# Building the first two blocks of expert 0 from the tokens of chunks 0 to 4 in a fused attention and mixture-of-experts kernel

**Profiler page.** The page is one execution under the profiler, slowest core; times in us unless marked ns, Lnnn a source line. Parts: engine busy times, 40 slices in busy tenths (PEclk is TensorE's granted clock), DMA queues, the critical chain, the costliest instruction groups (busy, mean ns, idle before and its releaser), DMA issues.

```text
span 414.2 us, 9189 instructions
## 1 busy us (share of the span) xinstructions
PE 382.6 (92%) x3271; PEld 347.8 (84%) x3272; DVE 273.6 (66%) x606; ACT 206.6 (50%) x436; POOL 152.7 (37%) x137
## 2 busy tenths in 40 slices
PE   6999999999996875999999999999999999999970
PEld 6777777778774764999999999999999999999960
DVE  4799889779678684674684776754684774663430
ACT  3765776775673410444644545443554635534330
POOL 4000000000012003265555575555565564755553
PEclk9999999999999998899999999999999999999995
DMA  5801011011060301038246265283137254333332
GB/s 168 304 2 53 2 51 51 0 51 51 0 203 2 107 2 54 26 55 219 48 87 179 46 171 98 46 216 58 24 64 214 48 136 120 59 56 58 56 62 29
DMA packets 29198, 33.94 MB, mean 82 GB/s; under 512 B 5926, under 2 KB 23280, under 8 KB 29168
## 3 DMA queue, kind: packets, MB, share of 16 engines
q0 software_dynamic: 9888, 13.39, 18.9%
q1 hardware_dynamic: 17296, 19.08, 13.7%
q10 hardware_dynamic: 1984, 1.08, 0.9%
HBM read 23.33 MB, written 10.95 MB: 83 GB/s over the span
## 4 chain that ended last, share of the span: by engine, by line
PE 83%; DVE 6%; issue 3%; ACT 3%; DMA 2%; POOL 1%; POOLq 1%; DVEq 0%; ACTq 0%
PE pS L1344 7%; PE pS L1346 6%; PE pS L1345 6%; PE pVY L1379 5%; PE pQG L1344 5%; PE pQG L1345 5%; PE pQG L1346 5%; PE pVY L1380 5%; PE pVY L1381 5%; PE pS L1115 4%; PE pVY L1064 3%; PE pX L1366 3%; PE pQG L1069 2%; PE pO L1183 2%; PE pX L1218 2%
## 5 line engine op out<-in xcount | busy, mean ns | idle before, releaser
L328 POOL DMA_INDIRECT out_dram<-ybuf,idx_s x50 | 84.9, 1699 | 61.7 <-ACT ybuf L568 49.7
L316 POOL DMA_INDIRECT xg<-token_rows,idx_g x56 | 58.8, 1050 | 72.7 <-DVE idx_g L949 35.5
L1344 PE MATMUL pS<-xhi,whi 128*128 128x256 f32 x200 | 60.1, 301 | 2.4 <-DVE xlo L981 2.4
L1379 PE MATMUL pVY<-whi,hhi 128*128 128x256 f32 x200 | 59.1, 296 | 0.6 <-DVE hlo L1006 0.6
L1346 PE MATMUL pS<-xhi,wlo 128*128 128x256 f32 x200 | 57.5, 287 | 0.0
L1345 PE MATMUL pS<-xlo,whi 128*128 128x256 f32 x200 | 57.3, 286 | 0.0
L1344 PE MATMUL pQG<-xhi,whi 128*128 128x256 f32 x200 | 56.5, 283 | 0.0
L1380 PE MATMUL pVY<-wlo,hhi 128*128 128x256 f32 x200 | 56.4, 282 | 0.0
L1381 PE MATMUL pVY<-whi,hlo 128*128 128x256 f32 x200 | 56.3, 282 | 0.0
L1345 PE MATMUL pQG<-xlo,whi 128*128 128x256 f32 x200 | 56.3, 282 | 0.0
L1346 PE MATMUL pQG<-xhi,wlo 128*128 128x256 f32 x200 | 56.2, 281 | 0.0
(11 more groups left out here) (227 smaller groups left out, 875.9 us busy)
## 6 DMA issues: line engine op xcount, KB each, us to landing
raw<-in_L_ffn_gate_w_dram SPq DMA_DIRECT2D x8, 512.0 KB, 3.9
raw<-in_L_ffn_up_w_dram SPq DMA_DIRECT2D x8, 512.0 KB, 5.2
raw<-in_L_ffn_down_w_dram SPq DMA_DIRECT2D x8, 512.0 KB, 6.2
out_dram<-x SPq DMA_DIRECT2D x7, 256.0 KB, 2.1
token_rows<-x2n SPq DMA_DIRECT2D x7, 256.0 KB, 2.2
xs<-in_L_attn_x_dram SPq DMA_DIRECT2D x2, 768.0 KB, 7.0
xg<-token_rows,idx_g POOLq DMA_INDIRECT x56, 2.8
out_dram<-ybuf,idx_s POOLq DMA_INDIRECT x50, 3.9
```

The lines of the kernel that those rows point to most:

```text
L316: e.indirect_dma_start(out=xg[:, u, :], out_offset=None, in_=rows[:, :], in_offset=bass.IndirectOffsetOnAxis(ap=idx_g[:, u:u + 1], axis=0) ...
L328: e.indirect_dma_start(out=sums[:, :], out_offset=bass.IndirectOffsetOnAxis(ap=idx_s[:, u:u + 1], axis=0), in_=ybuf[:, u * D:(u + 1) * D], ...
L1344: e.matmul(out_c, whi[q][:, w], xhi[:, x], start=(k == 0), stop=False)
L1379: e.matmul(y, hhi[h][:, x], whi[q][:, w], start=opens, stop=False, skip_group_check=True)
```

**Timings so far.**

| what | before |
|---|---|
| time, median of 3 (lowest to highest) | 415.22 us (414.85 to 417.3) |
| the profiled execution: its time, its span | 415.95 us, 414.2 us |
| busy: PE, VectorE, ScalarE, GpSimd | 382.6, 273.6, 206.6, 152.7 us |
| chain that ended last: PE, VectorE, ScalarE, DMA | 83%, 6%, 3%, 2% |
| mean granted TensorE clock | 0.979 of full speed |

**Reference program.**

```python
x = x + attn(layernorm(x), Wq, Wk, Wkg1, Wkg2, bkg2, Wv, Wg, bg, Wo)   # chunks of 128, a state from chunk to chunk
h = layernorm(x).reshape(-1, 256)                      # 2048 tokens
probs = softmax(h @ router_w.T)                        # 8 experts
w = top_p_weights(probs, 0.9)                          # largest first, until their sum exceeds 0.9
out = 0
for e in range(8):
    out = out + (silu(h @ gate_w[e].T) * (h @ up_w[e].T)) @ down_w[e].T * w[:, e:e + 1]
x = x + out
```

**Change tried.** Expert 0 gets a list of its own for its first 512 slots (`EARLY` = 4 tiles of 128), from chunks 0 to 4 (1280 tokens) alone. Step 6 decides for these tokens whether expert 0 is kept and stores the weights; step 7 counts them, builds the list and gathers block 0; block 1 follows. Where they are fewer than 512, `gap` moves the slots of the later tokens up to 512, and the slots between stay dummies. Their gate and up products stand inside step 7 and the routing, and those of down behind them; the pair's first two blocks of the loop are left out for expert 0. The weights of experts 0 and 1 are both split in steps 2 to 5, expert 1 is loaded from step 1 on, and the counting of the slots of chunks 0 to 4 for all experts comes after the routing products of step 7. The prefix sum of the block counts becomes one scan.

```diff
@@ sync
-            e.wait_ge(S["wlo_d"], 3)
-            load_expert(1)
+            e.wait_ge(S["early_wts_d"], 2)
+            store_weights(route_parts[0], "early_wts_st")
...
+            e.wait_ge(S["early_wts_st"], 16 * NB)
+            e.wait_ge(S["gathered"], 64)
             for part, c in enumerate(route_parts):
                 e.wait_ge(S["wts_d"], part + 1)
...
+                store_weights(c, "w_st")
@@ gpsimd
+            e.wait_ge(S["early_wts_st"], 16 * NB)
+            e.wait_ge(S["zrow_st"], 16 * (1 + 3 * NB))
+            e.wait_ge(S["xn_st"], 16 * early.stop // NB)
+            gather(0)
             e.wait_ge(S["rank_d"], 3)
...
+            gather(1)
...
+            gather(2)
+            gather(3)
             scatter(0, first=True)
@@ scalar
-            for m in range(3):
-                act_step(2 + m, True, True, True, split=(0, 0, m))
-            act_step(NCH - 3, True, True, True)
+            act_step(2, True, True, True, splits=((0, 0, 0),))
+            act_step(3, True, True, True, splits=((0, 0, 1), (0, 0, 2)))
+            act_step(4, True, True, True, splits=((1, 1, 0), (1, 1, 1)))
+            act_step(5, True, True, True, splits=((1, 1, 2),))
@@ vector, early_places
+                e.scalar_tensor_tensor(slot_i[:, 0, c], keep[:, 0, c], -float(4 * TOK), pEarlySlot[:, c], ALU.mult, ALU.add).then_inc(S["early_slot_d"], 1)
+                e.tensor_scalar(gap[:], pEarlySlot[:, c.stop:c.stop + 1], float(EARLY * P), float(EARLY * P), ALU.min, ALU.subtract).then_inc(S["gap_d"], 1)
...
@@ vector, vec_step, last step
                     gate_argument()
+                    early_places()
                     silu()
-                    route_keep(0)
+                    write_early_list()
+                    next_gather(0, 1)
                     gate_out()
+                    route_compare(0, ALU.is_gt)
                     residual(prv, pVY)
                     residual(n, pQK)
                     normalise2(prv)
-                    route_slots(0)
-                    route_places(0)
                     normalise2(n)
-                    e.wait_ge(S["slot_parts_d"], 2)
+                    early_weights(0)
+                    next_gather(1, 1, early=True)
+                    block_weights(0, 0, True)
+                    e.wait_ge(S["xhi_d"], 1)
+                    e.tensor_tensor(flat_of(xnT_lo), pEarlyX[:], flat_of(xnT_hi).bitcast(F32), ALU.subtract).then_inc(S["xlo_d"], 1)
+                    route_keep(0)
                     take_logits(prv)
-                    mark_columns(0, route_parts[0].start, route_parts[0].stop)
                     take_logits(n)
@@ vector, after the last step
             route_shift(1)
+            route_slots(0)
+            route_places(0)
             route_probs(1)
...
             route_keep(1)
+            vec_x(1)
+            early_weights(1)
             route_slots(1)
...
+            vec_hid(0, 0)
             write_list(0, 0)
-            next_gather(0, 1)
+            next_gather(2, 2, early=True)
+            vec_hid(0, 1)
+            vec_hid_low(0, 0)
...
+            write_list(1, second)
+            take(2)
+            next_gather(3, 3)
...
@@ tensor, count_kept
+                    e.matmul(pSlot[:, 0, c.stop:], gap_scale[:], gap[:].broadcast_to([P, NT + 1 - c.stop]), start=False, stop=False, skip_group_check=True)
@@ tensor, pe_step, last step
                     from_state()
+                    e.wait_ge(S["lg_d"], n - 1)
+                    count_early()
...
                     variance()
+                    build_early_list()
...
                     project_out(n, pQK)
-                    count_kept(0)
                     keep_clock(4)
                     e.wait_ge(S["out_log_d"], n + 1)
                     turn_x2(prv)
+                    turn_early(0, pEarlyX)
+                    e.wait_ge(S["lists_d"], 1)
                     route(prv)
                     turn_x2(n)
-                    keep_clock(3)
+                    e.wait_ge(S["xlo_d"], 1)
+                    first_hidden(pG[0], 0, 0, None, (0,))
                     route(n)
+                    count_kept(0)
+                    first_hidden(pG[0], 0, 0, "g_ps0", (1,))
+                    first_hidden(pU[0], 1, 0, "u_ps0")
+                    e.wait_ge(S["x2_d"], two(n))
+                    first_hidden(pG[1], 0, 1, "g_ps1")
+                    first_hidden(pU[1], 1, 1, None, (0,))
+                    turn_early(1, pXT)
@@ tensor, after the last step
-            keep_clock(12)
+            keep_clock(2, pVY)
             count_kept(1)
-            keep_clock(10)
+            first_hidden(pU[1], 1, 1, "u_ps1", (1,))
+            e.wait_ge(S["xlo_d"], 2)
+            gate_half(1, 0, 0, False)
             build_list(0)
-            keep_clock(18)
+            gate_half(1, 0, 1, False)
+            up_half(1, 0, 0, False)
+            down_half(0, 0, 0, "y_half_ps")
+            up_half(1, 0, 1, False)
+            down_half(0, 0, 1, "y_tile_ps")
+            build_list(1)
+            turn_x(2)
+            e.wait_ge(S["y_tile_d"], 1)
+            down_half(1, 0, 0, "y_half_ps")
...
-                    pe_block(b0, q, 1 - q, first and q == 0, ei + 1 if more or q == 0 else None)
-                    pe_block(b0 + 1, q, q, False)
+                    if not (first and q == 0):
+                        pe_block(b0, q, 1 - q, False, ei + 1 if more or q == 0 else None)
+                        pe_block(b0 + 1, q, q, False)
```

More of the change, by code:

```diff
@@ L221, in _ @@
             e.dma_start(rows[TOK:TOK + P, :], zrow[:]).then_inc(S["zrow_st"], 16)
+            for b in range(NB):
+                for n in range(route_parts[0].stop // NB, NCH):
+                    e.dma_start(token_rows[b, n * P:(n + 1) * P, :], zrow[:]).then_inc(S["zrow_st"], 16)
             def store_x2(n):
@@ L227, in store_rows, with store_weights @@
                 e.wait_ge(S["x2n_d"], NB * n + NB)
+                if n == route_parts[0].stop // NB:
+                    e.wait_ge(S["zrow_st"], 16 * (1 + 3 * NB))
                 e.dma_start(token_rows[:, bass.ds(n * P, P), 0:D].rearrange("b p d -> p b d"), x2n_of(n)[:]).then_inc(S["xn_st"], 16)
-            with e.Fori(0, NCH - 2) as n:
+            def store_weights(c, done):
+                for b in range(NB):
+                    e.dma_start(rows[b * T:(b + 1) * T, D:ROW].rearrange("(n p) c -> p n c", p=P)[:, c.start // NB:c.stop // NB],
+                                wts[:, c].rearrange("p (n b) c -> p n b c", b=NB)[:, :, b]).then_inc(S[done], 16)
+            for n in range(NCH - 2):
                 store_x2(n)
                 store_rows(n)
-            e.wait_ge(S["wlo_d"], 3)
-            load_expert(1)
+                if n == 1:
+                    e.wait_ge(S["wlo_d"], 1)
+                    load_part(1, 0)
+                elif n == 2:
+                    e.wait_ge(S["wlo_d"], 3)
+                    load_part(1, 1)
+                    load_part(1, 2)
+                elif n == 4:
+                    e.wait_ge(S["wlo_d"], 6)
+                    load_expert(2)
+            e.wait_ge(S["early_wts_d"], 2)
+            store_weights(route_parts[0], "early_wts_st")
             store_x2(NCH - 2)
@@ L237, in _ @@
             store_rows(NCH - 1)
+            e.wait_ge(S["early_wts_st"], 16 * NB)
+            e.wait_ge(S["gathered"], 64)
             for part, c in enumerate(route_parts):
                 e.wait_ge(S["wts_d"], part + 1)
[L241 to L245, removed]
+                store_weights(c, "w_st")
+            with e.Fori(3, E) as ei:
                 e.wait_ge(S["wlo_d"], 3 * ei)
                 load_expert(ei)
-            e.wait_ge(S["starts_d"], 2)
+            e.wait_ge(S["starts_d"], 1)
             n_blocks = e.value_load(starts[0:1, E:E + 1], min_val=MINB * E, max_val=MAXB * E)
@@ L317, in gather @@
                                          in_offset=bass.IndirectOffsetOnAxis(ap=idx_g[:, u:u + 1], axis=0)).then_inc(S["gathered"], 16)
+            e.wait_ge(S["early_wts_st"], 16 * NB)
+            e.wait_ge(S["zrow_st"], 16 * (1 + 3 * NB))
+            e.wait_ge(S["xn_st"], 16 * early.stop // NB)
+            gather(0)
+            e.wait_ge(S["rank_d"], 3)
+            e.tensor_tensor(ranks_before[:, early], ranks_before[:, early], ties[:, early], ALU.add).then_inc(S["rank_d"], 1)
+            e.wait_ge(S["rank_d"], 4)
+            e.tensor_tensor(ranks_before[:, early], ranks_before[:, early], other, ALU.mult).then_inc(S["rank_d"], 1)
+            gather(1)
+            e.sem_inc(S["scatter_turn"], 1)
+            e.wait_ge(S["w_st"], 16 * NB * len(route_parts))
+            e.wait_ge(S["x2_st"], 16 * NCH)
+            e.wait_ge(S["xn_st"], 16 * NCH)
             def scatter(b, first=False):
@@ L330, in scatter @@
                                          bounds_check=TOK - 1, oob_is_err=False).then_inc(S["scattered"], 16)
-            for b in range(AHEAD + 1):
-                gather(b)
```

(183 more changed lines are left out.)

227 lines of the change are left out of this document (93 added, 134 removed).

**Predicted.** TensorE was taken to bound the kernel from block 2 on, the routing chain before it. Likeliest sum: 415.2 - 13 (earlier block 2) + 9.5 (one more block) = 411.7; predicted 411.5 us, range 401 to 416.5.

**After the run.** Change in run time: -2.6%.

The changed kernel takes 404.5 us (median of 4, 404.25 to 404.75) against 415.04 us for the kernel before beside it: 0.974 of its time, with an interval of 0.9715 to 0.9765. The profiled executions took 404.75 and 415.95 us, with spans of 403.0 and 414.2 us.

The account below looks back on a forecast made before the run.

Parts of the forecast that it names:

- the 26th block: Padding of expert 0: about 266 late tokens from slot 512 need two blocks, four in all; chance 0.6.
- The price of a block: In the loop over blocks: one more block of 256 slots costs about 9.5 us.
- The other case that the prediction named: Expert 0 has at most 256 late tokens, so no block is added: time near 403.5 us.
- The gain in front of block 2: Block 2's first product at about 170 us instead of 182.93: some 13 us gained, or 11.
- the extra weight splits: In steps 3 to 5: if these steps pay for them, the gain is 11 us instead of 13.
- 2.5 us of added VectorE work: On the routing chain, an estimate: the list of all tokens is copied at about 156 us instead of 153.35.
- Behind the list: Gather lands 6.4 us after the list; rest of block 0, expert 1's list and splits in series, block 2 near 170.
- The way to a slower kernel: Inside step 7: TensorE waits for an early gather, losing 6 us, with one block more: 418 us; slower 0.08.

**Why the prediction was wrong.**

- **Main cause of the outcome.** The products of blocks 0 and 1, the first two blocks of 256 slots of expert 0, moved from behind the routing into TensorE's waits in it, as they need only the early tokens (chunks 0 to 4), and the number of blocks stayed at 25. Block 2, the first that needs the list of all tokens, started at 171.0 us in place of 182.9, 11.9 us earlier, and the lead held but for 0.7 us: the spans of the profiled executions differ by 11.2 us and the medians by 10.5 (404.5 for 415.04). With 88 of the 144 products of the two blocks left out, 10.4 us of TensorE's work at full speed, the changed kernel took only 2.1 us less (402.53): they run where TensorE would wait for VectorE. The weight splits and loads that came along are not the cause: with them alone the kernel before took 415.34 us beside 415.5.

- **The step that failed: the 26th block.** The prediction took expert 0 for an average expert, worked out from the bytes of the indirect DMAs as 710 tokens, 444 early and 266 late (chunks 5 to 7). The late ones start at slot 512 and have 256 slots before a fourth block of 256 is needed, so it counted that block, at a chance of 0.6: 415.2 - 13 + 9.5 = 411.7. The average was near (5,674 tokens over eight experts are 709), but the case hung on one expert: expert 0 has 683 tokens, 250 of them late, six under the bound of 256. With six more dummy slots the changed kernel took 404.68 us, with seven 413.66. The price of a block was sized well, 9.0 us for 9.5; that it would be paid was wrong. The other case that the prediction named, near 403.5 us with at most 256 late tokens, is the one that came. An average decided a question that has a step in it, with a margin of 2% of the expert's late tokens. That the block was not paid is the luck of the data: six of the eight experts have more than 256 late tokens.

- **The gain in front of block 2** was put at 13 us, or 11 if steps 3 to 5 of the attention paid for the extra weight splits, and measured 11.9; the splits cost nothing (415.34 us with them alone). The list of all tokens was to come at 156, 2.5 us of added VectorE work behind the 153.35 of before, and came at 157.58, 4.2 us behind. Of these, 1.5 us had arisen when VectorE copied the last routing logits (145.38 for 143.84). Most of the rest lies at the split of block 1, in front of the slots of the last tokens: block 1 is turned behind the early products, at 151.86, and VectorE waits 1.88 us for that turn. With 88 of these products left out VectorE did not wait there, and the list came at 155.84, 2.5 us behind. That equals the 2.5 us of the prediction, but 1.8 us of it had arisen by the last logits, and how much of that is added VectorE work is not shown.

- **Behind the list** the prediction let the gather of block 2 land 6.4 us after the list, as for block 0, and put the rest of block 0, the list of expert 1 and the splits in series behind it, some 14 us from the list to block 2 (156 to 170). The size was right, 13.4 us, and so was the series, but the gather is no link of it. VectorE waits 2.18 us for the list of expert 1, which TensorE makes behind the down products of block 0, and takes the gathered rows without a wait; the last half of down of block 1 follows, and then block 2.

- **The way to a slower kernel** that the prediction named, a 26th block together with an early gather that TensorE waits for inside step 7, did not come: TensorE waited 2.87 us there, but for VectorE, and it turned the early rows at 138.85 without a wait.

**What to carry to other kernels.**

Work that needs only a part of the data can be drawn into the waits of a serial stage. What it gains is the earlier start of the first piece that needs everything, not the length of the work that is moved: here 20.5 us were moved and 11.9 gained. Where padding or rounding makes whole pieces of work, read or vary the count of the very group that is padded; an average over the groups does not say on which side of the bound it lies, and a kernel with a margin of six slots can lose 9 us with other data. Work that is drawn into a chain's waits still stands in the engine's order, and delays what comes behind it there: the turn of block 1 stood behind the early products, and VectorE waited 1.88 us for it.

**What the hardware showed unexpectedly.**

VectorE's small operation on 128x2 elements took 0.17 us at its median, but 1.75 and 0.89 us where GpSimd worked on the ranks of the routing. GpSimd's timeline in the changed kernel:

```profile
134.19 1.54 POOL L344 TENSOR_TENSOR ranks_before<-ranks_before,ties 128x640 f32<-128x640 f32 x1
135.82 1.54 POOL L346 TENSOR_TENSOR ranks_before<-ranks_before,probs 128x640 f32<-128x640 f32 x1
```

GpSimd ended at 135.73 and 137.36, the two operations at 135.77 and 137.38. VectorE's additions between them, from 135.69 on, which read one input from the accumulators, took their usual 0.41 us. With the rank products moved from GpSimd to VectorE both small operations took 0.17 us. The Trainium skill, "Advanced Engine Details and Errata", section VectorE Performance Modes, says that VectorE's second port to the on-chip memory is shared with GpSimd and that instructions of GpSimd and two-port ones of VectorE block each other; this trace agrees, 1.75 us for 0.17, though it does not show which ports the small operation used. The kernel before has a larger case: beside the second of GpSimd's rank products (127.90, 1.54 us) VectorE's operation on 128x512 elements of the gate, with two inputs outside the accumulators, took 1.61 us at 128.38, where its median is 0.69.

TensorE's granted clock was 1.00 from 135 to 155 us before, where filling products stood. Busy time by stretches, with the granted clock third from the end:

```profile
135.00:145.00 10.00, 8.57 (x70) 7.71 (x71) 6.18 (x24) 4.72 (x16) 0.00 (x0) 1.00 0.38 111
145.00:155.00 10.00, 7.19 (x80) 6.87 (x79) 7.96 (x32) 1.07 (x1) 0.36 (x1) 1.00 0.04 2
```

In the changed kernel it was 0.69 from 135 to 145 and 0.80 from 145 to 155, with a wait of 2.87 us in front of 138.38; the slow products of block 0 there start 0.213 us apart and the others 0.118, the lower and the upper of the clock's two levels (1.2 and 2.4 GHz). With twelve more filling products in that wait the first stretch had 0.90 and the second 0.76: the slow products came later, the turn of block 1 still stood behind them, and the list of all tokens moved by 0.2 us alone. Near 170 us, behind the same wait of 1.58 us, the clock of 165 to 175 was 0.83 in the changed kernel and with six more dummy slots, and 1.00 with seven; what decides it is not shown.
